# Macaron layer, last stage: the second chunk's attention sums, reciprocals and residual are requested inside the attention stage's last group

## The chip, the cores and the metric

The kernel runs on one core of a Trainium2 chip. The metric is the device time of one execution in microseconds (us), the median of several runs. The core has five engines that run their own instruction streams: TensorE (PE in the profile; PEld is its weight load), VectorE (DVE), ScalarE (ACT), GpSimd (POOL) and SyncE (SP), which here issues every DMA. The engines meet only through semaphores.

## The reference

The input is x, float32, 8 x 1024 tokens of 256 features. The layer adds half of an FFN, then a 16-head causal attention (head size 16), then half of the same FFN again, each on a layer norm of x:

```
x = x + 0.5 * ffn(layernorm(x))
x = x + attn(layernorm(x))          # softmax(q k^T / 4, causal) v, then the output projection
x = x + 0.5 * ffn(layernorm(x))
ffn(y) = y @ W_shared.T + (w0 + w1) * (y @ W_expert.T) + bias
# w0, w1: the two largest of softmax(y @ W_gate), divided by their sum; all experts share W_expert
```

## The kernel before

The program has three stages, each a block of its own; at the end of a block all engines meet at a barrier, and the next block's code starts behind it.

- **Stage A** (`stage_a`) goes over 16 chunks of 512 tokens: first FFN, residual x1, and q, k, v, all stored to scratch in device memory (`scr_x` in the profile is x1).
- **Stage B** (`stage_b`) goes over 32 groups of 4 heads. ACT takes the exponentials, PE forms the scores and the products with v. Beside each head's weighted sum (the numerator) PE makes the softmax's denominator, and both are stored to `scr_o`, 256 KB for each half of a group. The first group and the last stand outside the loop.
- **Stage C** (`stage_c`) goes over the 16 chunks again: attention output = numerator x reciprocal of the denominator (`on`, 128 x 2 x 512), split into a high and a low part (`oh`, `ol`), output projection on PE, residual with x1 (giving x2), layer norm, and the second FFN.

The first seven batches' denominators (112 rows of heads) are final before the last group is. So in stage B's last group SP loads them (`b_den`, L1005), DVE inverts them (L1134), SP stores them to `scr_r` (L1012) and, once they have landed, reads them back spread over partitions (`rden`, L478). A buffer object `First` (here `chunk`) holds what stage C needs of chunk 0: `num` (L471, two DMAs of 256 KB), `rden` (L478, two of 256 KB) and `x1` (L482, 512 KB). DVE forms `on` for chunk 0 still in stage B (L1137).

Stage C's SP stream starts with the same loads for chunk 1 into buffers of stage C (`c_num`, `c_rden`, `c_x`), the last batch's 16 rows of denominators (L1444), and chunk 2's loads into `num`, `rden`. POOL divides chunk 1 (L1470) once these have landed and once chunk 0's `oh` and `ol` are made, since there is one buffer `on`; then POOL makes `ol` of chunk 1 (L1475), and only after that, in its program order, the reciprocal standard deviation of chunk 0's layer norm (L246 to L250). The name `c_x` in the profile stands both for the buffer of x1 and for x2.

In this stage a step c does, on PE: tile 0 of the output projection of chunk c (L173), the transposes of chunk c-1's normalised rows (L268), tiles 1 to 3 of the projection, then the FFN of chunk c-1 (L173, L1297, L1300). ACT's stream begins with a wait for POOL's memset of `c_ffn_ex` (L1463), though the first instruction that reads what it protects is the exponential of step 2 (L1321):

```
act.wait_ge(c_ready, 1)
```

The order of everything is written out by hand; there is no scheduler.

Of the kernel before, what the change touches and what calls it, by code (L numbers as in the profile page):

```python
# [26 lines left out]
P = 128  # L27
B, T, E = 8, 1024, 256
# [3 lines left out]
CHUNK = 512  # L32
TPC = CHUNK // P
NCHUNK = B * T // CHUNK
KC = E // P
# [91 lines left out]
class Arena:  # L127


    def __init__(self, nc, ctx, hold=None):  # L130
        self.nc, self.ctx, self.hold = nc, ctx, hold
# [321 lines left out]
class First:  # L453
# [4 lines left out]
    def __init__(self, ar):  # L458
        self.num = ar.sb("num", [P, KC, CHUNK])
        self.rden = ar.sb("rden", [P, KC, CHUNK])  # L460
        self.on = ar.sb("on", [P, KC, CHUNK])
        self.x1 = ar.sb("x1", [P, TPC, E])
        self.o_loaded = ar.sem("o_loaded")
        self.x1_loaded = ar.sem("x1_loaded")
        self.on_ready = ar.sem("on_ready")
# [401 lines left out]
def stage_b(nc, psum, pairs_of_banks, const, scratch, ahead, chunk):  # L867
    ident, _, zero, *_, hold = const
    with ExitStack() as ctx:
        ar = Arena(nc, ctx, hold)  # L870
# [86 lines left out]
        @block.sync  # L957
        def _(sp):
            def load(g):


                ahead.load(sp, scratch, g.at(1) % NG, qs[g.buf], ks[g.buf], stacked[g.buf])

            def load_v(g):
                i = g.at(1)
                b, gg = i // GPB, i % GPB
                sp.dma_start(vin[:], scratch["v_b"][bass.ds(b, 1), :, :, bass.ds(gg, 1)].rearrange(
                    "a k p g n -> p (a k) (g n)")).then_inc(v_loaded, 16)

            def place_ones():  # L970

                sp.wait_ge(ones_ready, 1)
                for n in range(NBUF):
                    for half in (0, HALF):
                        sp.dma_start(ks[n][half + SROWS:half + SROWS_M, :, :].bitcast(F32),
                                     ones[:]).then_inc(ones_placed, 16)

            def place_m(g):
                sp.wait_ge(m_out, g.at(1, 1))
                for n, half in enumerate((0, HALF)):  # L980
                    sp.dma_start(qs[g.buf][half + SROWS:half + SROWS_M, :, :].rearrange(
                        "r g (i p) -> r (g i) p", p=P).bitcast(F32),
                        mt[n * GH * KT:(n + 1) * GH * KT, :].bitcast(F32)).then_inc(m_placed[g.buf], 16)

            def store(g, half):
                sp.wait_ge(o_out, g.at(2, half + 1))
                sp.dma_start(scratch["o"][bass.ds(g.at(1), 1), :, half].rearrange("a r n -> (a r) n"),
                             o[:, half, :]).then_inc(o_stored[half], 16)

            load_v(Group(0, 0))  # L990
            place_ones()
            place_m(Group(0, 0))

            def step(g, last):
                if not last:
                    if not g.first:
                        sp.wait_ge(s_tile, g.at(TILES))
                    load(g.next(2))
                    sp.wait_ge(vx_ready, g.at(1, 1))
                    load_v(g.next(1))  # L1000
                if last:

                    for half in range(2):
                        sp.wait_ge(o_stored[half], 16 * (NG - GPB))
                    sp.dma_start(den[:], scratch["o_rows"][0:EARLY, D].rearrange("r f n -> r (f n)")).then_inc(den_loaded, 16)  # L1005
                    chunk.load_num(sp, scratch, 0)
                    chunk.load_x1(sp, scratch, 0)
                if not g.first:
                    store(g.next(-1), 1)
                if last:  # L1010
                    sp.wait_ge(r_ready, 1)
                    sp.dma_start(scratch["r"][0:EARLY, :], den[:]).then_inc(r_stored, 16)  # L1012
                else:
                    place_m(g.next(1))
                store(g, 0)

            groups(sp, step)
            sp.wait_ge(r_stored, 16)
            chunk.load_rden(sp, scratch, 0)
            store(Group(0, NG - 1), 1)  # L1020
            for half in range(2):
                sp.wait_ge(o_stored[half], 16 * NG)
# [363 lines left out]
def stage_c(nc, psum, const, io, scratch, chunk):  # L1386
    ident, mhalf, zero, hbias, wh, wl, hold = const
    with ExitStack() as ctx:
        ar = Arena(nc, ctx, hold)
        banks = {"T": psum[0:2], "X": psum[2:4], "S": psum[4:6]}  # L1390
        o_bank = psum[6:8]
        num = [chunk.num, ar.sb("c_num1", [P, KC, CHUNK])]
        rden = [chunk.rden, ar.sb("c_rden1", [P, KC, CHUNK])]
        x1 = [chunk.x1, ar.sb("c_x11", [P, TPC, E])]
        on, on_ready = chunk.on, chunk.on_ready
        o_loaded = [ar.sem(f"c_o_loaded{n}") for n in range(2)]
        x1_loaded = [ar.sem(f"c_x1_loaded{n}") for n in range(2)]
        LOADS = chunk.LOADS
        oh = [ar.sb(f"c_oh{n}", [P, KC, CHUNK], F32R) for n in range(2)]
        ol = [ar.sb(f"c_ol{n}", [P, KC, CHUNK], F32R) for n in range(2)]  # L1400
# [17 lines left out]
        c_ready = ar.sem("c_c_ready")  # L1418
# [4 lines left out]
        @block.sync  # L1423
        def _(sp):
            def load_o(c, turn):

                chunk.load_num(sp, scratch, c, num[turn], o_loaded[turn])
                chunk.load_rden(sp, scratch, c, rden[turn], o_loaded[turn])

            def load_x1(c, turn):  # L1430
                chunk.load_x1(sp, scratch, c, x1[turn], x1_loaded[turn])

            def step(c, parity, o_next, out3, x_next):
                if o_next:
                    sp.wait_ge(on_ready, c * KC + 2 * KC)
                    load_o(c + 3, 1 - parity)
                if out3:
                    ffn.store(sp, io, c - 3, 1 - parity)
                if x_next:
                    sp.wait_ge(x2_ready, c * 2 + 2)  # L1440
                    load_x1(c + 2, parity)

            load_o(1, 1)
            sp.dma_start(den[:], scratch["o_rows"][EARLY:B * H, D].rearrange("h f (q n) -> h (f q) n", n=T * H // P)).then_inc(den_loaded, 16)  # L1444
            load_x1(1, 1)
            sp.wait_ge(on_ready, KC)
            load_o(2, 0)
            sp.wait_ge(r_ready, 1)
            sp.dma_start(scratch["r"][EARLY:B * H, :].rearrange("h (q n) -> (h q) n", n=T * H // P), den[:]).then_inc(r_stored, 16)
            sp.wait_ge(r_stored, 16)  # L1450
            for c in range(3):
                step(c, c % 2, True, False, True)
            turns(sp, 3, NCHUNK - 3, lambda c, parity: step(c, parity, True, True, True))
            step(NCHUNK - 3, (NCHUNK - 3) % 2, False, True, True)
            for c in range(NCHUNK - 2, NCHUNK + 2):
                step(c, c % 2, False, True, False)
            ffn.store(sp, io, LAST, LAST % 2, last=True)
            for turn in range(2):
                sp.wait_ge(ffn.stored[turn], NCHUNK * 8)
# [40 lines left out]

        @block.scalar
        def _(act):
            act.wait_ge(c_ready, 1)

            def high(c, turn):
                if not (isinstance(c, int) and c < 2):
                    act.wait_ge(op_ready, c * TPC - TPC)
                for ch in range(KC):
                    act.wait_ge(on_ready, c * KC + ch + 1)
                    act.copy(oh[turn][:, ch, :], on[:, ch, :]).then_inc(oh_ready, 1)  # L1510

            def step(c, parity, prev2, prev, here, nxt):
                turn = 1 - parity
                fresh = isinstance(c, int) and c < 3
                if prev:
                    ln.act_high(act, c - 1)
                if prev2:
                    ffn.act_exp(act, c - 2)
                if nxt:
                    high(c + 1, turn)  # L1520
                if prev:
                    for t in range(3):
                        ffn.act_tile(act, c - 1, t, turn, fresh)
                if here:
                    ln.act_normalise(act, c, x2[parity], not prev)
                if prev:
                    ffn.act_tile(act, c - 1, 3, turn, fresh)
                if prev2:
                    ffn.act_scale(act, c - 2, parity)

            high(0, 0)
            step(0, 0, False, False, True, True)
            step(1, 1, False, True, True, True)
            step(2, 0, True, True, True, True)
            turns(act, 3, LAST, lambda c, parity: step(c, parity, True, True, True, True))
            step(LAST, 1, True, True, True, False)
            step(NCHUNK, 0, True, True, False, False)
            ffn.act_exp(act, LAST)
# [162 lines left out]
```

## Time and profile before

| | us |
|---|---|
| median of 3 runs | 1317.42 |
| lowest and highest | 1315.37, 1318.98 |
| the profiled execution's own time | 1315.5 |
| its span, first to last instruction | 1313.7 |
| PE busy | 1232.8 (94%) |
| DVE, ACT, POOL busy | 1105.7, 920.8, 434.4 |
| mean granted TensorE clock | 0.971 |

The page gives busy shares over the whole span, but the change concerns some tens of microseconds around the border of stages B and C, at 1114.5 us. There the views in order of time are to be read: the timelines of the engines, the chain of work that ended last, and the table of short windows. In a timeline a row is start, duration, engine, line, operation; in brackets stands how long the engine was idle before and what released it. An SP row's duration is that of issuing, not of the transfer.

### The profile page before, as it was taken

The numbers are of one execution on the slowest core, as the hardware profiler recorded it, in microseconds if no ns is written. First come the engines' busy times: TensorE is split into PE (matmuls) and PEld (weight loads), VectorE is DVE, ScalarE is ACT, GpSimd is POOL, SyncE is SP. The second block draws the span as 40 slices with busy tenths as digits, with TensorE's granted clock in tenths as the row PEclk, the third lists the DMA queues.
The fourth block names the chain that finished last, engine by engine and source line by source line (L and its number), as shares of the span: only waits on it lengthen the run. The fifth ranks groups of instructions, "written<-read, shape, count | busy, mean of one in ns | idle before, by whom it ended". The sixth has DMA issues, their size and how long they took to land. (4 is left out here: it accounts for less than half of the span.)

```text
span 1313.7 us, 36528 instructions
## 1 busy us (share of the span) xinstructions
PE 1232.8 (94%) x9331; PEld 830.1 (63%) x9331; DVE 1105.7 (84%) x3904; ACT 920.8 (70%) x1858; POOL 434.4 (33%) x843
## 2 busy tenths in 40 slices
PE   3999999997999999999999999999999996799996
PEld 3988888875555555555555555555555552699996
DVE  4788888877999999999999999999999994467775
ACT  3666666640787887888888888887888887356664
POOL 3433333301222322322322322322322222577772
PEclk9999999997899999999999999999999999799998
DMA  3366665793464664664664654654654753556651
GB/s 116 129 224 224 224 224 222 241 264 102 77 112 83 101 109 82 104 105 82 109 100 82 109 101 86 109 97 90 109 93 94 105 92 112 189 171 198 197 161 65
DMA packets 121853, 173.74 MB, mean 132 GB/s; under 512 B 44012, under 2 KB 71788, under 8 KB 121804
## 3 DMA queue, kind: packets, MB, share of 16 engines
q1 hardware_dynamic: 121816, 173.30, 56.2%
q8 instruction: 17, 0.28, 0.1%
q14 instruction: 20, 0.16, 0.0%
HBM read 96.08 MB, written 76.02 MB: 131 GB/s over the span
## 5 line engine op out<-in xcount | busy, mean ns | idle before, releaser
L441 DVE CUSTOM_DVE_ANT_0 junk<-banks,mask 128x768 bf16<-128x768 f32 (+7 forms) x1036 | 727.0, 753 | 5.4 <-issue 5.3
L1085 ACT ACTIVATE b_probs<-banks 128x512 f32<-128x512 f32 x1152 | 597.7, 610 | 133.4 <-PE banks L1190 129.4
L1209 PE MATMUL banks<-b_probs,b_vx 128*32 128x512 f32 (+3 forms) x3072 | 308.2, 496 | 4.3 <-POOL b_probs L1045 2.0
L1190 PE MATMUL banks<-qs,ks 50*128 50x512 f32 (+3 forms) x1056 | 308.3, 390 | 0.8 <-ACT b_probs L1085 0.4
L434 PE MATMUL banks<-ks,qs 48*128 48x512 f32 (+3 forms) x1056 | 281.8, 388 | 14.4 <-DVE pm L441 11.1
L434 PEld LDWEIGHTS banks<-ks,qs 48*128 48x128 f32 x1056 | 170.9, 190 | 153.7 <-DVE pm L441 125.5
L166 POOL TENSOR_TENSOR hold_pool<-zero 128x1 f32<-128x1 f32 x192 | 37.0, 193 | 587.3 <-ACT b_probs L1085 444.8
L1190 PEld LDWEIGHTS banks<-qs,ks 50*128 50x128 f32 x1056 | 166.7, 187 | 27.1 <-ACT b_probs L1085 20.8
L1045 POOL TENSOR_SCALAR_AFFINE_SELECT b_probs<-b_probs 128x512 f32<-128x512 f32 x256 | 158.3, 636 | 0.0
L1190 PE MATMUL banks<-b_qs,b_ks 50*128 50x512 f32 (+2 forms) x480 | 142.7, 387 | 0.2
L1209 PEld LDWEIGHTS banks<-b_probs,b_vx 128*32 128x32 f32 x3072 | 70.7, 108 | 109.1 <-issue 80.6
L434 PE MATMUL banks<-b_ks,b_qs 48*128 48x512 f32 (+2 forms) x499 | 128.3, 375 | 3.3 <-DVE pm L441 3.3
L434 PEld LDWEIGHTS banks<-b_ks,b_qs 48*128 48x128 f32 x499 | 78.0, 184 | 68.4 <-DVE pm L441 56.1
L173 PE MATMUL banks<-wh,a_ln_xh 128*128 128x256 f32 (+1 forms) x384 | 113.8, 296 | 5.8 <-DVE a_ln_xl L280 5.8
L173 PE MATMUL banks<-wh,a_ln_xl 128*128 128x256 f32 (+1 forms) x384 | 110.5, 288 | 0.0
L173 PE MATMUL banks<-wl,a_ln_xh 128*128 128x256 f32 (+1 forms) x384 | 110.2, 287 | 0.0
L258 ACT ACTIVATE a_ln_xn<-a_x,a_ln_nbias,a_ln_rstd 128x256 f32<-128x256 f32 x128 | 72.3, 592 | 22.0 <-POOL a_ln_nbias L250 21.6
L441 DVE DVE_READ_ACCUMULATOR2_ANT pm<- 128x1 f32 x1036 | 86.4, 83 | 0.0
L1190 PEld LDWEIGHTS banks<-b_qs,b_ks 50*128 50x128 f32 x480 | 76.5, 184 | 9.7 <-ACT b_probs L1085 7.0
L173 PEld LDWEIGHTS banks<-wh,a_ln_xh 128*128 128x128 f32 x384 | 74.6, 194 | 10.3 <-issue 4.9
L163 DVE MEMSET hold_dve<- 128x1 f32 x662 | 39.1, 59 | 43.9 <-PE banks L434 29.7
L173 PEld LDWEIGHTS banks<-wl,a_ln_xh 128*128 128x128 f32 x384 | 74.7, 195 | 0.7
(118 smaller groups left out, 1941.6 us busy)
## 6 DMA issues: line engine op xcount, KB each, us to landing
scr_qk<-a_qk SPq DMA_DIRECT2D x64, 512.0 KB, 3.0
qs<-scr_qk SPq DMA_DIRECT2D x132, 128.0 KB, 4.5
ks<-scr_qk SPq DMA_DIRECT2D x132, 128.0 KB, 5.1
scr_o<-b_o SPq DMA_DIRECT2D x64, 256.0 KB, 3.5
b_qs<-scr_qk SPq DMA_DIRECT2D x66, 128.0 KB, 3.9
b_ks<-scr_qk SPq DMA_DIRECT2D x66, 128.0 KB, 4.4
a_x<-x SPq DMA_DIRECT2D x16, 512.0 KB, 3.4
scr_x<-a_x SPq DMA_DIRECT2D x16, 512.0 KB, 2.7
```

The source lines that it names most:

```text
L163: dve.memset(self.dve_out[:, col:col + 1], 0.0)
L166: pool.tensor_tensor(self.pool_out[:, col:col + 1], zero[:, 0:1], zero[:, 1:2], ALU.add)
L173: last = pe.matmul(out, a, b, start=(n == 0), stop=(n == len(terms) - 1))
L258: act.activation(self.xn[:, t, :], x[:, t, :], ACT.Identity, scale=self.rstd[:, t:t + 1], bias=self.nbias[:, t:t + 1]).then_inc(self.xn_re ...
L434: last = pe.matmul(bank[:, off:off + w], qs[head_rows(h, SROWS), h // 2, i * P:(i + 1) * P], ks[head_rows(h, SROWS), h // 2, k0:k0 + w], s ...
L441: ins = dve.tensor_tensor_reduce(self.junk[:, u % 2, off:off + w], pair[:, off:off + w], self.mask[:, 2 * BANK - w:2 * BANK], 1.0, 0.0, AL ...
L1045: ins = pool.affine_select(out=blk, in_=blk, compare_op=ALU.is_ge, fill=0.0, base=0, pattern=[[0, GH], [1, P]], channel_multiplier=-1)
L1085: act.activation(probs[:, PROB_BUF[s], h, :], score_bank(g, t, last)[:], ACT.Exp).then_inc(p_ready, 1)
L1190: done = pe.matmul(score_bank(g, t, last)[:, off:off + w], ks[g.buf][head_rows(h, SROWS_M), h // 2, j * P:(j + 1) * P], qs[g.buf][head_row ...
L1209: last = pe.matmul(o_bank[2 * D * h:2 * D * (h + 1), col:col + w], vx[g.buf][:, j, h, :], probs[:, PROB_BUF[src], h, off:off + w], start=( ...
```

## The change

Chunk 1 gets its own buffers and semaphores in `First`, so that they exist in stage B. SP requests its numerators and residual in stage B's last group behind those of chunk 0, and its reciprocals behind those of chunk 0. Stage C's SP stream no longer has these five DMAs. ACT's wait for POOL's memset moves from the head of its stream to the head of step 2.

```
@@ class First, __init__ @@
+        self.num1 = ar.sb("num1", [P, KC, CHUNK])
+        self.rden1 = ar.sb("rden1", [P, KC, CHUNK])
+        self.x11 = ar.sb("x11", [P, TPC, E])
+        self.o_loaded1 = ar.sem("o_loaded1")
+        self.x1_loaded1 = ar.sem("x1_loaded1")
@@ stage_b, sync, last group @@
                     chunk.load_num(sp, scratch, 0)
                     chunk.load_x1(sp, scratch, 0)
+                    chunk.load_num(sp, scratch, 1, chunk.num1, chunk.o_loaded1)
+                    chunk.load_x1(sp, scratch, 1, chunk.x11, chunk.x1_loaded1)
@@ stage_b, sync, after the groups @@
             sp.wait_ge(r_stored, 16)
             chunk.load_rden(sp, scratch, 0)
+            chunk.load_rden(sp, scratch, 1, chunk.rden1, chunk.o_loaded1)
             store(Group(0, NG - 1), 1)
@@ stage_c @@
-        num = [chunk.num, ar.sb("c_num1", [P, KC, CHUNK])]
-        rden = [chunk.rden, ar.sb("c_rden1", [P, KC, CHUNK])]
-        x1 = [chunk.x1, ar.sb("c_x11", [P, TPC, E])]
+        num = [chunk.num, chunk.num1]
+        rden = [chunk.rden, chunk.rden1]
+        x1 = [chunk.x1, chunk.x11]
...
-        o_loaded = [ar.sem(f"c_o_loaded{n}") for n in range(2)]
-        x1_loaded = [ar.sem(f"c_x1_loaded{n}") for n in range(2)]
+        o_loaded = [ar.sem("c_o_loaded0"), chunk.o_loaded1]
+        x1_loaded = [ar.sem("c_x1_loaded0"), chunk.x1_loaded1]
@@ stage_c, sync @@
-            load_o(1, 1)
             sp.dma_start(den[:], scratch["o_rows"][EARLY:B * H, D]...)
-            load_x1(1, 1)
             sp.wait_ge(on_ready, KC)
             load_o(2, 0)
@@ stage_c, scalar @@
-            act.wait_ge(c_ready, 1)
...
             step(1, 1, False, True, True, True)
+            act.wait_ge(c_ready, 1)
             step(2, 0, True, True, True, True)
```

On SP, stage B's last group and the border, before (L1005 is the load of the denominators, L987 the stores of a group's halves, L1012 the store of the reciprocals):

```order
L1005 DMA b_den<-scr_o 112x1024 [waits b_o_stored1,b_o_stored0]
L471 DMA num<-scr_o 128x1x512 x2
L482 DMA x<-scr_x 128x1024
L987 DMA scr_o<-b_o 128x512 [waits b_o_out]
L1012 DMA scr_r<-b_den 112x1024 [waits b_r_ready]
L987 DMA scr_o<-b_o 128x512 [waits b_o_out]
L478 DMA rden<-scr_r 128x1x512 [waits b_r_stored]
L478 DMA rden<-scr_r 128x1x512
L987 DMA scr_o<-b_o 128x512 [waits b_o_out]
L869 UNCONDITIONAL_BRANCH [waits b_o_stored1,b_o_stored0]
```

And now (five lines further down in the file; every buffer of chunk 1 reads as `num`, `rden`, `x` too):

```order
L1010 DMA b_den<-scr_o 112x1024 [waits b_o_stored1,b_o_stored0]
L476 DMA num<-scr_o 128x1x512 x2
L487 DMA x<-scr_x 128x1024
L476 DMA num<-scr_o 128x1x512 x2
L487 DMA x<-scr_x 128x1024
L992 DMA scr_o<-b_o 128x512 [waits b_o_out]
L1019 DMA scr_r<-b_den 112x1024 [waits b_r_ready]
L992 DMA scr_o<-b_o 128x512 [waits b_o_out]
L483 DMA rden<-scr_r 128x1x512 [waits b_r_stored]
L483 DMA rden<-scr_r 128x1x512 x3
L992 DMA scr_o<-b_o 128x512 [waits b_o_out]
L874 UNCONDITIONAL_BRANCH [waits b_o_stored1,b_o_stored0]
```

Three DMAs have come ahead of the store of the reciprocals, and two ahead of the last store of stage B. On SP at the head of stage C, before (L1449 stores the last batch's reciprocals):

```order
L471 DMA c_num<-scr_o 128x1x512 x2
L478 DMA c_rden<-scr_r 128x1x512 x2
L1444 DMA c_den<-scr_o 128x1x128
L482 DMA c_x<-scr_x 128x1024
L471 DMA num<-scr_o 128x1x512 [waits on_ready]
L471 DMA num<-scr_o 128x1x512
L478 DMA rden<-scr_r 128x1x512 x2
L1449 DMA scr_r<-c_den 128x128 [waits c_r_ready]
L471 DMA c_num<-scr_o 128x1x512 [waits on_ready,c_r_stored]
```

And now:

```order
L1451 DMA c_den<-scr_o 128x1x128
L476 DMA num<-scr_o 128x1x512 [waits on_ready]
L476 DMA num<-scr_o 128x1x512
L483 DMA rden<-scr_r 128x1x512 x2
L1455 DMA scr_r<-c_den 128x128 [waits c_r_ready]
L476 DMA num<-scr_o 128x1x512 [waits on_ready,c_r_stored]
```

The last batch's denominators and chunk 2's loads now come first; the wait for the stored reciprocals ahead of chunk 3's loads is still there.

## Rows read from the trace of the kernel before

**Rows 1.** Chain of work that ended last, head of stage C: start, us, what.

```profile
1116.62 7.57 DMA c_rden<-scr_r
...
1124.36 2.48 POOL on L1470 x2
1126.84 2.44 POOL c_ol L1475 x2
```

**Rows 2.** Timeline of PE.

```profile
1129.34 0.58 PE L173 MATMUL banks<-wh,c_oh 128*128 128x256 f32 x1 [7.87 <-POOL c_ol L1475]
...
1134.19 0.56 PE L173 MATMUL banks<-wh,c_oh 128*128 128x256 f32 x1
...
1137.72 0.28 PE L173 MATMUL banks<-wh,c_ol 128*128 128x256 f32 x1
```

**Rows 3.** Timeline of DVE.

```profile
1105.50 1.31 DVE L1137 TENSOR_TENSOR on<-num,rden 128x512 f32<-128x512 f32 x2 [9.84 <-DMA rden<-scr_r]
1115.45 1.29 DVE L1581 TENSOR_TENSOR c_ol<-on,c_oh 128x512 fp32r<-128x512 f32 x2 [8.64 <-ACT c_oh L1510]
...
1123.12 0.28 DVE L239 BATCH_NORM_AGGREGATE c_ln_mv<-c_ln_stats 128x2 f32<-128x6 f32 x3
1124.47 0.95 DVE L1590 RECIPROCAL c_den<-c_den 128x128 f32<-128x128 f32 x1 [1.07 <-DMA c_den<-scr_o]
```

**Rows 4.** Timeline of POOL.

```profile
1106.21 1.09 POOL L1045 TENSOR_SCALAR_AFFINE_SELECT b_probs<-b_probs 128x512 f32<-128x512 f32 x1
...
1129.24 0.20 POOL L246 TENSOR_TENSOR c_ln_nmean<-zero,c_ln_mv 128x4 f32<-128x4 f32 x1
...
1141.76 2.54 POOL L1470 TENSOR_TENSOR on<-c_num,c_rden 128x512 f32<-128x512 f32 x2
```

**Rows 5.** Timeline of ACT.

```profile
1114.80 1.14 ACT L1510 CAST c_oh<-on 128x512 fp32r<-128x512 f32 x2 [3.55 <-POOL c_ffn_ex L1463]
...
1146.51 1.14 ACT L1510 CAST c_oh<-on 128x512 fp32r<-128x512 f32 x2
```

**Rows 6.** Windows: length, busy of PE, PEld, DVE, ACT, POOL, granted clock, DMA share, GB/s.

```profile
1095.00:1097.00 2.00, 1.74 (x20) 0.80 (x20) 0.66 (x1) 2.00 (x5) 1.36 (x3) 1.00 0.97 358
...
1123.00:1125.00 2.00, 0.00 (x0) 0.00 (x0) 0.90 (x6) 0.00 (x0) 0.64 (x1) 0.68 0.56 200
...
1127.00:1129.00 2.00, 0.00 (x0) 0.00 (x0) 0.00 (x0) 0.49 (x1) 2.00 (x2) 0.50 0.52 203
...
1137.00:1139.00 2.00, 2.00 (x17) 2.00 (x17) 1.33 (x4) 0.24 (x1) 1.28 (x2) 0.91 0.76 172
```

**Rows 7.** A later window, same columns.

```profile
1161.50:1190.00 28.50, 28.20 (x238) 27.99 (x237) 21.40 (x81) 16.95 (x39) 22.66 (x28) 1.00 0.62 189
```

**Rows 8.** Timeline of SP.

```profile
1085.21 0.73 SPq L471 DMA_DIRECT2D num<-scr_o  x1
...
1090.98 0.68 SPq L471 DMA_DIRECT2D num<-scr_o  x1
...
1095.69 0.36 SPq L1012 DMA_DIRECT2D scr_r<-b_den  x1
...
1099.79 1.27 SPq L478 DMA_DIRECT2D rden<-scr_r  x2
1111.28 0.34 SPq L987 DMA_DIRECT2D scr_o<-b_o  x1
1114.64 1.29 SPq L471 DMA_DIRECT2D c_num<-scr_o  x2
...
1125.45 0.35 SPq L1449 DMA_DIRECT2D scr_r<-c_den  x1
1131.04 1.27 SPq L471 DMA_DIRECT2D c_num<-scr_o  x2
```

**Rows 9.** The page, groups by line: count, busy, mean ns.

```profile
L1045 POOL TENSOR_SCALAR_AFFINE_SELECT b_probs<-b_probs 128x512 f32<-128x512 f32 x256 | 158.3, 636 | 0.0
```

**Rows 10.** Chain of work that ended last, entry into ACT's loop.

```profile
1153.80 2.56 issue
```

## The prediction

> **What bounds the kernel now.** I read the page first: PE is 94% busy over the span, so a gain has to come from a place where PE waits. The 40 slices show one such place in the second half, around 1110 to 1140 us, the border of stages B and C. There I read the chain of waits, then the timelines engine by engine, then short windows for the clock and the DMAs.
>
> The chain shows what the border's second half hangs on. The last of chunk 1's reciprocals takes 7.57 us from the end of its request until POOL may go on; POOL then divides (2.48 us) and forms `ol` (2.44 us) [rows 1]. PE stood idle 7.87 us until that `ol` was there [rows 2]. One more thing stands behind it on POOL: chunk 0's reciprocal standard deviation, started at 1129.24 [rows 4], though DVE had its variances ready at 1123.12 + 0.28 = 1123.40 [rows 3]. It waited only because POOL works in program order. Chunk 0's normalised rows, their transposes and the first FFN follow from it. So the path through the border is loads of chunk 1, POOL, normalisation, transposes, and from PE's first dense stretch at 1134.19 [rows 2] on PE has work. In the later stage PE is busy 28.20 of 28.50 us [rows 7]: a shift of its start is carried to the end.
>
> **Loads out of the way of POOL.** Chunk 1's products have their data at the stage's start, if the second pair of reciprocals has landed (below). What POOL then waits for is chunk 0's `ol`, since there is one `on`: DVE ends it at 1115.45 + 1.29 = 1116.74 [rows 3]. Division 2.48 gives 1119.3. ACT casts the second half 0.6 later (1.14 for two [rows 5]), and `ol` (2.44, its first half beside that cast) ends at 1121.9. The standard deviation of chunk 0 can start when DVE is through, 1123.40, with a handoff of under 0.1 us at 1123.48. That is 1.6 us after POOL is free, so DVE, not POOL, is late next. Against 1129.24 this is **5.8 us** earlier, and ACT's normalisation, the transposes and PE's dense stretch move by the same: 1134.19 becomes 1128.4.
>
> There is one thing that speaks for a slower POOL: it now divides while DVE does the bias operations behind `ol`. In stage B one POOL selection took 1.09 us beside DVE's products at 1105.50 [rows 3, 4], against 636 ns on average [rows 9], 0.45 more. Two bias operations have two SBUF inputs (L1584, L1586), so twice 0.45 = 0.9, under the cover of 1.6: no term. The Trainium skill (SBUF — State Buffer, "SBUF: two separate sides") says that DVE with two SBUF inputs and GpSimd take one shared port pair as an exclusive lock, the loser fully blocked. The longer selection agrees. By that rule the sum would be the same as long as fewer than four such blocks fall in.
>
> **ACT's wait moved.** ACT's first cast began at 1114.80, released by POOL's memset [rows 5], while SP was running at 1114.64 [rows 8]. At most 0.16 is won; I take **0.1**. In step 2 the wait is satisfied long before and costs nothing.
>
> **The clock.** PE's granted clock was 0.50 from the idle stretch on (0.68 in 1123 to 1125, 0.50 in 1127 to 1129) and came back in 1137 to 1139 (0.91) [rows 6], the levels of 1.2 and 2.4 GHz. So the 18 matmuls of projection tiles 1 to 3 ran at half: 17 intervals from 1134.19 to 1137.72 [rows 2] are 3.53 us. At full clock an instruction comes every 28.20 / 238 = 0.1185 us [rows 7], 2.0 us for the same. That is 1.5 us. With the change PE idles about 0.5 us after its first 24 matmuls, does tile 0 of chunk 1, then waits some 2.5 us for the first transposes. Whether the clock falls in that shorter gap no row tells. The bounds: 1.6 won (with the last transposes) if it does not fall; 0.2 lost if it falls and comes back as late behind dense work as before. I take **0.8**, the middle, and keep both.
>
> **What stage B pays.** SP issues three more DMAs, some 0.7 us each (the numerators' 0.68 [rows 8]), between 1091.7 and the store of the reciprocals at 1095.69 [rows 8]. They fit, as that store waits for DVE's inversion. But their 256 + 256 + 512 KB = 1.05 MB lie in the DMA rings ahead of it. At 358 GB/s, the rate of just this stretch, that is 2.9 us; at 203 GB/s, the rate of the 2 KB rows in stage C, 5.2 us [rows 6]. The read back was requested at 1099.79 [rows 8] and becomes 1102.7 to 1105.0. From that request to DVE's products took 5.7 us (1105.50 [rows 3]), and they take 1.31: they end at 1109.7 to 1112.0. Stage C started at 1114.64 [rows 8], so 2.6 to 4.9 us of slack are left. Chunk 1's two reciprocal loads, 0.52 MB, follow: 2.6 us more at 203 GB/s, so they land at 1111.0 to 1113.3. The stage's last store is issued at 1111.28 [rows 8] and may queue behind them by 0 to 2.0 us, and the barrier waits for it. I take **0.5 lost**, since the stretch itself ran at the fast rate. POOL's division comes later than 1116.7 and does not see them.
>
> **Chunk 3's loads.** These wait for the last batch's reciprocals to be stored, and that stays: DVE's inversion (1124.47 before [rows 3]) can come right behind the aggregates, at 1123.5, its store at 1124.4. Before, store to next load took 1131.04 - 1125.45 = 5.6 us [rows 8], in a ring that was full. Chunk 3's requests so come at 1130.0 or sooner, about 1 us earlier than before, not 5.8. Their 1.05 MB take 5.2 us at 203 GB/s and 1 to 2 us until the first byte, so they land by 1137.0. POOL would like to divide at 1141.76 - 6.6 = 1135.2 [rows 4]; with 2.54 for the division it ends by 1139.5. ACT takes that product at 1146.51 - 6.6 = 1139.9 [rows 5]. So it is covered, barely: nothing in the sum, up to 2 us lost if the store lands as slowly and the loads take the 9.6 us that chunk 1's took from first request to use (1114.64 [rows 8] to 1124.36 [rows 1]).
>
> **Sum.** -5.8 - 0.1 - 0.8 + 0.5 = -6.2 us. The profiled execution took 1315.5 us (span 1313.7 and 1.8 around it), so 1309.3 for one like it. It lies 1.9 under the median of 1317.42, and from the median the sum gives 1311.2; I say 1311.
>
> **Rivals.**
> - *Late reciprocals lengthen stage B.* Both slow rates hold, the closing store queues the full 2.0 us and the clock gives nothing back: -5.9 + 2.0 + 0.2 = -3.7, about 1314. For it: the store's place behind four loads in the new order. Against it: 358 GB/s in that stretch. It would be within 0.3% of before. 14%.
> - *The gain is given back at a later wait.* ACT stood 2.56 us for nothing but issue at its loop's entry [rows 10], and SP stood 5 us between two requests right after its loop (1085.21 to 1090.98 [rows 8]), both where code has just branched. If ACT's stop grows to SP's size, 2.5 us, or chunk 3's loads cost their 2, the gain is about 3.7: 1313.7. 11%. For it: chunk 3's thin cover; against it: nothing at the loop's entry changes but its time.
> - *SP stops twice more in stage B (the slower side).* The mechanism is the same 5.04 us stop between requests, falling among the added straight-line DMAs ahead of the store of the reciprocals. Two such stops, 10.1 us, on 2.6 us of slack make stage B 7.5 longer: -6.2 + 7.5 = +1.3, 1318.7; from 8.8 us of stops on it is slower than before. Against it: ten requests at stage C's head went out without one. 5%. The Trainium skill (Runtime: NRT & Kernel Launch, "Instruction fetch mechanics") says that prefetch is sequential and only a taken branch out of the window stalls; the stop behind the loop agrees, and by that rule this rival does not occur, as the added code has no branch.
> - *The change does not do what it says*, because POOL is held by something besides the loads: its other waits are met at 1116.74, so only 2%, at 1317.
>
> The forecast keeps 68%; the case of a clock that stays full (-7.4, about 1310) is inside it.
>
> **Range and chances.** A measurement of this kernel tells about 0.3%, 4 us, from no change. The forecast's own range is 1309 to 1313, its scatter that of the runs before (1315.37 to 1318.98). 1307.5 to 1315.5 takes in both bounds of clock and store and most of the first two rivals. Faster by over 4 us: nearly all of the forecast and half of the first two rivals, 0.78. Within: 0.17. Slower: 0.05.
>
> **What would show it.** Right: POOL's first division about 2 us after stage C's start instead of 9.7; PE's gap of 7.87 split into one under 1 us and one of 2 to 3; the standard deviation directly behind DVE's aggregates; the interval from stage C's start to the first dense stretch 5.8 us shorter. Clock: 0.50 or 1.00 in that stretch. Stage B: DVE's products at 1108 to 1111 instead of 1105.5, the border at 1114.6 to 1116.6. Wrong: a border later than 1118, a new wait of POOL for chunk 3's `rden` that ACT sees, or a later interval of stage C longer than before.

## The result, and the profile after

| | before | changed |
|---|---|---|
| median, 20 runs each | 1316.53 us | 1314.19 us |
| lowest to highest | 1313.46 to 1318.98 | 1308.61 to 1317.6 |
| profiled span | 1313.7 us | 1312.1 us |

The ratio is 0.9983 with a 95% interval of 0.9975 to 0.9991: 2.3 us faster, where 6.2 were forecast. Two more comparisons of the same kernel (e1, e12 below) gave 0.9970 and 0.9984. The median stands inside the stated range, at its upper part, and partly by luck: the kernel before came out at 1316.53 us in this comparison, 0.9 us under the 1317.42 from which I had reckoned. The gain is 3.9 us short of the forecast.

The requests went where the order showed. SP's timeline of the changed kernel, from stage B's last group to the head of stage C:

```profile
1085.05 6.80 SPq L476 DMA_DIRECT2D num<-scr_o  x2
1091.91 0.44 SPq L487 DMA_DIRECT2D x<-scr_x  x1
1092.40 1.27 SPq L476 DMA_DIRECT2D num<-scr_o  x2
1093.71 0.90 SPq L487 DMA_DIRECT2D x<-scr_x  x1
...
1095.64 0.36 SPq L1019 DMA_DIRECT2D scr_r<-b_den  x1
...
1103.53 2.55 SPq L483 DMA_DIRECT2D rden<-scr_r  x4
1113.69 0.34 SPq L992 DMA_DIRECT2D scr_o<-b_o  x1
1116.35 0.62 SPq L1451 DMA_DIRECT2D c_den<-scr_o  x1
```

Against [rows 8] the store of the reciprocals is issued at the same time, the read back 3.7 us later (2.9 to 5.2 forecast). The stage's last store is issued 2.4 us later than before, and stage C starts at 1116.35 instead of 1114.64.

The timelines of POOL and of DVE at the head of stage C, which answer to [rows 3, 4]:

```profile
1118.44 2.70 POOL L1476 TENSOR_TENSOR on<-num,rden 128x512 f32<-128x512 f32 x2 [1.97 <-DVE c_ol L1586]
1121.09 2.75 POOL L1481 TENSOR_TENSOR c_ol<-on,c_oh 128x512 fp32r<-128x512 f32 x2
1127.31 0.20 POOL L246 TENSOR_TENSOR c_ln_nmean<-zero,c_ln_mv 128x4 f32<-128x4 f32 x1 [3.47 <-DVE c_ln_mv L239]
```

```profile
1118.21 0.29 DVE L1588 TENSOR_SCALAR c_bh<-hbias 128x256 fp32r<-128x256 f32 x1
1118.53 1.46 DVE L1589 TENSOR_TENSOR c_bl<-hbias,c_bh 128x256 f32<-128x256 f32 x1
1120.03 1.26 DVE L1590 TENSOR_SCALAR c_bt<-c_bh,ident 128x256 f32<-128x256 f32 x1
1121.32 1.38 DVE L1591 SCALAR_TENSOR_TENSOR c_brow<-c_bl,ident,c_bt 128x256 fp32r<-128x256 f32 x1
1122.74 1.19 DVE L1592 TENSOR_SCALAR c_twos<-ident 128x128 fp32r<-128x128 f32 x1
1123.96 0.69 DVE L1557 TENSOR_TENSOR c_x<-banks,x 128x512 f32<-128x512 f32 x1
```

POOL has its data: its first division starts 2.1 us after the stage's start, released by DVE's `ol` and not by a DMA. It is then done early and waits 3.47 us for DVE. DVE needs 5.7 us for five bias operations, the last four each about as long as one POOL operation. Before, the same five took 1.9, and DVE then stood idle 1.29 us for PE before its first residual (`c_x`):

```profile
1116.66 0.28 DVE L1583 TENSOR_SCALAR c_bh<-hbias 128x256 fp32r<-128x256 f32 x1
1116.98 0.43 DVE L1584 TENSOR_TENSOR c_bl<-hbias,c_bh 128x256 f32<-128x256 f32 x1
1117.44 0.35 DVE L1585 TENSOR_SCALAR c_bt<-c_bh,ident 128x256 f32<-128x256 f32 x1
1117.83 0.48 DVE L1586 SCALAR_TENSOR_TENSOR c_brow<-c_bl,ident,c_bt 128x256 fp32r<-128x256 f32 x1
1118.35 0.23 DVE L1587 TENSOR_SCALAR c_twos<-ident 128x128 fp32r<-128x128 f32 x1
1119.87 0.69 DVE L1552 TENSOR_TENSOR c_x<-banks,x 128x512 f32<-128x512 f32 x1 [1.29 <-PE banks L173]
```

The chain of waits now leads through these operations and not through `c_rden` [rows 1] (columns: start, us, what):

```profile
1118.53 1.47 DVE c_bl L1589
...
1120.03 1.27 DVE c_bt L1590
...
1121.32 1.39 DVE c_brow L1591
1122.74 1.20 DVE c_twos L1592
1123.96 0.70 DVE c_x L1557
```

PE's timeline and two windows, which answer to [rows 2, 6]. The gap of 7.87 us is now one of 1.16 and one of 4.05. The clock fell again, and came back within the projection's tiles 1 to 3 (0.87 in 1133 to 1135), in this profile sooner after their start than before:

```profile
1124.80 0.36 PE L173 MATMUL banks<-wh,c_oh 128*128 128x256 f32 x1 [1.16 <-DVE c_x L1557]
...
1129.80 2.81 PE L268 MATMUL banks<-ident,c_ln_xn 128*128 128x128 f32 x8 [4.05 <-ACT c_ln_xn L258]
1132.26 0.56 PE L173 MATMUL banks<-wh,c_oh 128*128 128x256 f32 x1
```

```profile
1131.00:1133.00 2.00, 1.98 (x9) 1.72 (x9) 0.59 (x1) 1.17 (x3) 0.56 (x1) 0.50 0.46 112
1133.00:1135.00 2.00, 2.00 (x17) 2.00 (x16) 1.80 (x5) 1.27 (x3) 1.17 (x1) 0.87 0.64 214
```

In stage B two things made the border late. The first shows in a window and in ACT's timeline: PE ran partly at half clock there (1.00 before), and ACT once waited for it:

```profile
1099.00:1103.00 4.00, 3.64 (x20) 1.20 (x20) 0.00 (x0) 2.28 (x6) 0.00 (x0) 0.57 0.96 339
```

```profile
1102.91 6.47 ACT L1093 ACTIVATE b_probs<-banks 128x512 f32<-128x512 f32 x13 [1.72 <-PE banks L1198]
```

The second is POOL's last selection, beside which DVE's later products now fall (1.22 us elsewhere, for two):

```profile
1109.47 0.71 POOL L166 TENSOR_TENSOR hold_pool<-zero 128x1 f32<-128x1 f32 x1 [1.18 <-ACT b_probs L1093]
1110.12 1.68 POOL L1053 TENSOR_SCALAR_AFFINE_SELECT b_probs<-b_probs 128x512 f32<-128x512 f32 x2
```

```profile
1109.43 1.29 DVE L1145 TENSOR_TENSOR on<-num,rden 128x512 f32<-128x512 f32 x2 [13.82 <-DMA rden<-scr_r]
```

For all profiles I read the same distances, each a difference of two rows: from the load of the denominators (`b_den`) to SP's first request of stage C (border); from there to the standard deviation (L246), to the first FFN's bias matmul, and to the end of the span (stage C).

| profile | border | to std. dev. | to first FFN | stage C | ratio to before (95%) |
|---|---|---|---|---|---|
| before | 29.8 | 14.6 | 23.9 | 199.1 | |
| e7: before, bias in B, waits | 30.6 | 15.3 | 23.8 | 200.9 | 1.0006 (0.9991 to 1.0022) |
| e4: before, bias in B | 35.9 | 15.5 | 25.0 | 200.3 | 1.0037 (1.0017 to 1.0058) |
| e9: before, ACT written out | 29.1 | 16.1 | 25.1 | 200.0 | 0.9983 (0.9970 to 0.9996) |
| changed | 31.7 | 11.0 | 19.4 | 195.7 | 0.9983 (0.9975 to 0.9991) |
| e1: changed | 30.8 | 11.0 | 19.9 | 197.0 | 0.9970 (0.9954 to 0.9987) |
| e12: changed | 32.2 | 11.0 | 20.7 | 198.3 | 0.9984 (0.9968 to 1.0000) |
| e3: late products | 30.0 | 11.0 | 19.4 | 195.5 | 0.9971 (0.9952 to 0.9990) |
| e6: POOL after bias | 30.0 | 9.5 | 19.1 | 196.5 | 0.9970 (0.9954 to 0.9985) |
| e2: bias in B | 37.2 | 9.5 | 19.1 | 194.2 | 1.0001 (0.9984 to 1.0019) |
| e5: bias in B, waits | 29.5 | 9.0 | 18.0 | 196.2 | 0.9975 (0.9961 to 0.9989) |
| e8: e5 and e3 | 29.8 | 8.5 | 17.3 | 197.1 | 0.9964 (0.9951 to 0.9978) |
| e11: e8 again | 30.9 | 9.5 | 19.1 | 194.4 | 0.9957 (0.9940 to 0.9974) |
| e10: e8, ACT written out | 29.9 | 9.0 | 18.0 | 195.4 | 0.9961 (0.9945 to 0.9977) |

### The profile page after: what moved, and what is told of

It reads as the page before. It is cut to its first block and busy times, and to the rows that moved or that the text cites. A ratio compares the mean times of both kernels' runs of the same rounds, so it can differ in the third digit from the quotient of the medians.

```text
span 1312.1 us, 36528 instructions
## 1 busy us (share of the span) xinstructions
PE 1233.6 (94%) x9331; PEld 828.8 (63%) x9331; DVE 1109.1 (85%) x3904; ACT 921.3 (70%) x1858; POOL 436.7 (33%) x843
```

## The experiments

Theory A, formed from these rows: DVE and POOL cannot work at once on such operations; since the change has given POOL its data early, its four operations fall beside DVE's bias operations, and DVE's path is 2.2 us longer than I reckoned. The rivals: an accident of one profile (the clock in stage B), or a DVE slow for some other reason.

**e1, the changed kernel again.** No edit.

> The changed kernel once more, for a second profile. Theory A (DVE and POOL block each other in both stages): DVE's five bias operations take 5.7 us again instead of 1.9, its products (L1145) and POOL's last selections overlap again, and the border (SP's first request of stage C) lies 1 us or more later than 1114.6. Theory B (the border moved only because PE ran at half clock from about 1099 to 1103, an accident of the one profile): with the clock at 1.00 there the border comes back to 1115.0 or earlier. Ratio to before 0.997 to 0.999.

1314.25 us against 1317.33. The bias operations took 5.7 us again. Border 30.8: the half clock was there again at the same place (from 14.8 us after the load of the denominators on). The expected overlap of the products with POOL's selections hardly occurred: DVE began them (1112.30) only in the last selection, POOL's two took their usual 1.22 us, and it was DVE whose two took 1.57 instead of 1.29. With the half clock at this place in 3 of 3 profiles of exactly this kernel and in e7's of the other kind, but in none of the ten others, I can tell what it costs (ACT's last exponential ends 24.7 instead of 23.2 us after that load, so 1.6), not whether the change makes it likelier.

**e2, the bias operations in stage B.**

```
                     dve.reciprocal(den[:], den[:]).then_inc(r_ready, 1)
+                    chunk.bias(dve, hbias, ident)     # the five operations, buffers in First
                     dve.wait_ge(chunk.o_loaded, chunk.LOADS)
...
-            bias = Chain(dve, bias_chain, 0)          # and its five operations, stage_c
```

> The changed kernel with DVE's five bias operations moved from stage C's head to stage B's last group, behind the inversion, where DVE idles 13.8 us. Theory A (port lock with POOL's division): DVE's first residual comes 2.2 us sooner after stage C's start (5.3 instead of 7.6 us), the standard deviation 14.6 - 5.8 = 8.8 us after it instead of 11.0, and the time falls by about 2 us against the changed kernel, ratio to before about 0.9967. Theory B (DVE waits for something else, such as semaphores or DMA): the residual stays at 7.6 and the time does not move.

In stage C it did what theory A says: the standard deviation 9.5 us after the start instead of 11.0. But the kernel took 1317.39 us, 3 more than the changed one, because the border had moved to 37.2. POOL's and DVE's timelines of e2 in stage B:

```profile
1089.65 7.55 POOL L1067 TENSOR_SCALAR_AFFINE_SELECT b_probs<-b_probs 128x512 f32<-128x512 f32 x2
1097.18 0.36 POOL L166 TENSOR_TENSOR hold_pool<-zero 128x1 f32<-128x1 f32 x1
```

```profile
1090.02 6.55 DVE L1156 RECIPROCAL b_den<-b_den 112x1024 f32<-112x1024 f32 x1 [0.88 <-DMA b_den<-scr_o]
1096.49 0.23 DVE L480 TENSOR_SCALAR f_bh<-hbias 128x256 fp32r<-128x256 f32 x1
```

Two selections that take 1.22 us took 7.55, until 0.6 us after the end of DVE's inversion, which is about one selection's length, and PE and ACT stood behind them (PE 5.66 us idle, released by POOL). The first bias operation reads nothing that the inversion writes.

**e4, the same edit in the kernel before**, as a control.

> The kernel before, with the bias operations moved to stage B as well. They stood in DVE's idle time and beside no POOL operation there, so theory A says no change (within 0.5 us, ratio 0.9996 to 1.0004). If the operations cost something by themselves (theory C: the move pays whatever POOL does), the time falls by 1 to 2 us here too.

1324.0 us, 6.7 more than before in the median (ratio 1.0037): neither expectation. POOL's two selections took 7.44 us in the same place. So the damage of e2 comes from the move itself.

**e5 and e7, one wait between the inversion and the bias operations**, in the changed kernel and in the one before.

```
                     dve.reciprocal(den[:], den[:]).then_inc(r_ready, 1)
+                    dve.wait_ge(r_ready, 1)
                     chunk.bias(dve, hbias, ident)
```

> As e2, with one wait more: DVE waits for its own inversion to be finished (the semaphore it raises) before the first bias operation. In e2 and e4 one POOL selection lasted through the whole inversion (6.4 us more), as in no kernel where DVE's next instruction was held by a semaphore. Theory A1 (an operation lined up right behind the inversion takes the shared port for it): with the wait POOL's selections are back at 0.6 to 1.3 us, the border at 30 to 31 us after the load of the denominators, the standard deviation 8.8 us after stage C's start, and the time 2 us below the changed kernel's. Theory A2 (the inversion itself blocks POOL, by address or by the place of the selection): the selection stays at 7 us and the time at e2's.

> The kernel before with the bias operations in stage B and the same wait: the control to e4 (which took 6.7 us more than before). Theory A1: within 0.5 us of before. Theory A2: 6 us slower as e4.

e5 took 1312.59 us, e7 1317.79 (ratio 1.0006, no change). POOL's timeline of e5 at the same selections and at the head of stage C:

```profile
1088.79 1.22 POOL L1067 TENSOR_SCALAR_AFFINE_SELECT b_probs<-b_probs 128x512 f32<-128x512 f32 x2
...
1116.44 2.52 POOL L1488 TENSOR_TENSOR on<-num,rden 128x512 f32<-128x512 f32 x2 [1.97 <-DVE c_ol L1598]
1118.92 2.52 POOL L1493 TENSOR_TENSOR c_ol<-on,c_oh 128x512 fp32r<-128x512 f32 x2
1123.31 0.20 POOL L246 TENSOR_TENSOR c_ln_nmean<-zero,c_ln_mv 128x4 f32<-128x4 f32 x1 [1.86 <-DVE c_ln_mv L239]
```

So one wait, which costs DVE nothing, decides over 6 us of POOL's time, and the ratio goes from 1.0001 to 0.9975 and from 1.0037 to 1.0006 with it: A1 holds and A2 falls. The inversion does not hinder POOL; an operation lined up right behind it does, for as long as the inversion runs. And with the bias operations gone from stage C the standard deviation comes at 9.0 us, where the prediction's working has 8.8.

**e6, POOL divides after the bias operations.**

```
             pool.wait_ge(ol_ready, KC)
+            pool.wait_ge(bias_chain, 5)
             divide(1, 1)
```

> The changed kernel, in which POOL starts chunk 1's division only when DVE's bias operations are through. Theory A (exclusive port): the bias operations take 1.9 us instead of 5.7, DVE's first residual comes 5.3 us after stage C's start instead of 7.6; POOL is through with chunk 1 about 9.1 us after the start, the standard deviation follows then (11.0 in the changed kernel), and the time falls by 1.5 to 2 us although POOL does the same work 2 us later. Theory B (DVE slow for another reason): POOL's later start makes the time 0 to 1 us longer.

DVE's and POOL's timelines of e6:

```profile
1118.42 0.43 DVE L1590 TENSOR_TENSOR c_bl<-hbias,c_bh 128x256 f32<-128x256 f32 x1
...
1119.79 0.23 DVE L1593 TENSOR_SCALAR c_twos<-ident 128x128 fp32r<-128x128 f32 x1
1121.30 0.69 DVE L1558 TENSOR_TENSOR c_x<-banks,x 128x512 f32<-128x512 f32 x1 [1.29 <-PE banks L173]
```

```profile
1120.26 2.53 POOL L1476 TENSOR_TENSOR on<-num,rden 128x512 f32<-128x512 f32 x2 [3.90 <-DVE c_twos L1593]
1122.74 2.50 POOL L1481 TENSOR_TENSOR c_ol<-on,c_oh 128x512 fp32r<-128x512 f32 x2
1125.74 0.20 POOL L246 TENSOR_TENSOR c_ln_nmean<-zero,c_ln_mv 128x4 f32<-128x4 f32 x1 [0.50 <-DVE c_ln_mv L239]
```

POOL starts 1.9 us later than it could, and the standard deviation comes 1.5 us sooner than in the changed kernel. The bias operations are back at 0.23 to 0.48 us. The time, 1312.39 us (0.9970), lies below the changed kernel's, but the intervals overlap: the gain is shown in the profile, not by the time.

**e3, DVE's products wait for POOL's last selection; e8 and e11, this and e5 together.**

```
                     dve.wait_ge(chunk.o_loaded, chunk.LOADS)
+                    dve.wait_ge(p_masked, NG * ND)
```

> The changed kernel, in which DVE's products for chunk 0 wait until POOL has made its last selection of stage B. Theory A: POOL's last selections take 0.64 and 1.23 us again instead of 0.64 and 1.68, and its small operation ahead 0.19 instead of 0.71; the border comes 1.0 us earlier, the time falls by about 1. Theory B (the border is late because of the DMA backlog or of PE's clock): the border does not move, or moves with the clock alone.

> e5 and the late products of e3 together: neither stage has DVE and POOL on two-input operations at once. Theory A: 2 us below the changed kernel by the bias operations and up to 1 more where the products met POOL's last selections; ratio to before 0.9955 to 0.997. Otherwise equal to e3 (0.9971).

> e8 once more on the same chip as the changed kernel: a difference of 1.5 to 2 us to it if DVE's 2 us carry through to the end; 0 to 1 if they are lost at the loop's entry. Stage C's first FFN 17.3 to 18.0 us after its start, as in e5 and e8.

> The changed kernel a third time, to be compared with e11 on the same chip: bias operations 5.7 us long again, first FFN 19.4 to 19.9 us after stage C's start, ratio to before 0.997 to 0.998.

e3: 1313.4 us, ratio 0.9971; beside e1's 0.9970 on the same chip that is no difference, where about 1 us was expected. Its selections took 0.64 and 1.22 us and its border came at 30.0. But the half clock's 1.6 us are missing in its profile too, and e1 had 1.22 without the edit. In the two other profiles of the changed kernel the selections took 1.68, which with the small operation ahead of them is 1.0 us in the first and 0.5 in e12; the products meet them in some executions only. e8 took 1311.95 us (0.9964) and e11, the same kernel, 1311.32 (0.9957). e12, the changed kernel on e11's chip, took 1314.88 (0.9984). The difference, 3.6 us, is more than the 1.5 to 2 that I expected, with intervals that overlap (0.9940 to 0.9974 and 0.9968 to 1.0000). Two expectations on the distances missed: the first FFN came 19.1 us after stage C's start in e11 (17.3 to 18.0 expected) and 20.7 in e12 (19.4 to 19.9). e8's kernel has the lowest ratios that were measured, about 5 us under before, but its intervals overlap those of e5 and e6, and e11's overlaps e12's. As with e6, what keeping DVE and POOL apart gives is shown in the profiles and only likely by the times.

**e9 and e10, ACT's loop of stage C written out**, in before and in e8.

```
-            turns(act, 3, LAST, lambda c, parity: step(c, parity, True, True, True, True))
+            for c in range(3, LAST):
+                step(c, c % 2, True, True, True, True)
```

> The kernel before with ACT's loop over chunks 3 to 14 of stage C written out, so that ACT does not branch there. In nine profiles ACT stood 2.6 to 4.4 us at the loop's entry between two normalisations (issue), and TensorE's clock then fell in seven of them. If that stop is the code fetch behind the branch and lies on the path, it goes, and the time falls by 2.5 to 5 us (ratio about 0.997). Rival: written-out code stops for its fetch somewhere else, or the loss is made up later: no change.

> e8 (bias operations in stage B, late products) with ACT's loop written out as well. If the stop swallows part of what the earlier start of stage C's work brings, this gains more over e8 than e9 does over before, 3 to 6 us; if the two are independent, the same 2.5 to 5. Ratio to before 0.992 to 0.994.

e9 took 1314.63 us (0.9983), e10 1312.03 (0.9961, as e8); 2.5 to 5 us were expected of e9 over before, and as much or more of e10 over e8. ACT's timeline of e9:

```profile
1156.51 1.09 ACT L258 ACTIVATE c_ln_xn<-c_x,c_ln_nbias,c_ln_rstd 128x256 f32<-128x256 f32 x2 [3.42 <-issue]
```

The stop is still there, between the same two normalisations, with no branch near. My reason for it, the branch, falls. The DMA records say more: in each of the 14 profiles a single 8 KB packet on a queue of the kind `instruction` (q14) ends within the stop, 1.3 us before ACT goes on (before: 1155.04, ACT at 1156.35; e9: 1155.18 and 1156.51). So it looks like a fetch of ACT's code at a fixed place, in a loop or not; no run here moved that place. It lasted 2.56 us in the profile of before [rows 10], 3.3 to 3.6 in the three other profiles of that kind, and 2.9 to 4.4 in the ten others. e9's profile does not show where its 2 us come from: stage C is 200.0 us long in it. That stays open.

## Why the prediction was wrong

**The step that failed: "DVE is late next, at 1123.48".** The path behind POOL was right (POOL waits for DVE's variances), but I took DVE's time from a trace in which POOL had stood idle beside it. I had the lock in hand, saw one selection longer by 0.45 us [rows 4, 9], and put it at no term: I reckoned it as a delay of POOL, which had 1.6 us of cover, with two operations affected. What the runs showed: DVE is the one that loses, four of its five operations lose, and each loses 0.9 to 1.0 us, since it lasts about as long as a POOL operation. That is 3.8 us (5.7 against 1.9). DVE's only cover was the 1.29 us for which it had stood waiting for PE. Two waits of 0.16 us fell away besides (ACT's at the head and a second one of DVE for PE), so 2.2 us were left at the standard deviation, which came 11.0 us after the stage's start instead of 8.8. The term of 5.8 us became 3.6 (14.6 to 11.0). e2, e5, e6, e8, e10 and e11, which keep the two apart, have 8.5 to 9.5, so 5.1 to 6.1 us: the working holds where its premise does. This is the cause shown best, by two different edits. (The 14.6 is itself the lowest of its kind: e7, e4 and e9 have 15.3 to 16.1.)

The Trainium skill (SBUF — State Buffer, "SBUF: two separate sides") calls the port pair an exclusive lock: whichever of the two operations starts first has it for the whole instruction, and "the other fully blocks". The sizes in the trace agree: DVE's four operations each end 0.1 to 0.3 us behind one of POOL's. By that sentence either engine may lose, and the question to ask of every cover was DVE's, not only POOL's. On DVE's side the passage names, beside two SBUF inputs, an operation "in a 2-port perf mode", which my count of two left out; whether L1590 (`c_bt`) and L1592 (`c_twos`), with one SBUF tensor as input, ran in such a mode no row shows.

**The border.** I forecast 0.5 us for the last store's place behind `rden`. In the first pair that did not occur: from the last store to stage C it took 2.7 us in the changed kernel (1113.69 to 1116.35) and 3.4 before [rows 8]. Over all profiles it took 2.5 to 4.4 with the new order (mean 3.1, ten profiles) and 2.6 to 3.4 with the old (mean 2.9, four); the 4.4 is e11's, in which loads were still moving (193 GB/s) when the store was requested, so such a wait can occur. The border was 0.9 to 2.3 us later in the three profiles of the changed kernel than in before's. Two causes have their rows: PE's half clock, 1.6 us in all three, and DVE's products beside POOL's last selections, 1.0 in the first and 0.5 in e12. The second is a cost of the change (the products came at 24.8 instead of 20.7 us after the load of the denominators). Whether the first is one stays open; the six variants that have the new order of requests and neither cause have a border of 29.5 to 30.9, near before's 29.8, so the new order by itself costs little. SP's added requests went out without a stop of their own in all ten profiles that have them.

**ACT's wait.** Right: ACT's first cast starts with SP's first request now (1116.35, both), where it had been 0.16 later [rows 5, 8].

**The clock.** It fell in the shorter gap too. In the first pair it looks as forecast: from the standard deviation to the first FFN it took 23.9 - 14.6 = 9.3 us before, 19.4 - 11.0 = 8.4 after; 0.9 won, 0.8 forecast. But that was luck: e1 and e12, the same kernel, have 8.9 and 9.8, and e7, e4 and e9, of before's kind, 8.5, 9.5 and 9.0. The means are 9.0 and 9.1, so the profiles show no gain from the clock; the forecast's lower bound was nearer. (The middle of its bounds, 1.6 and -0.2, is 0.7 and not 0.8.)

**Chunk 3's loads.** Right: requested at 1129.66 (1130.0 or sooner forecast), and POOL divides chunk 3 at 1138.99 directly behind its small operations, with no wait for a DMA. (From 1114.64 to 1124.36 are 9.7 us, not the 9.6 of the prediction; nothing hangs on it.)

**"A shift of its start is carried to the end".** Only in part. Over the profiles of the before kind stage C is 199.1 to 200.9 us long (mean 200.1, four profiles), over the changed kernel and e3 195.5 to 198.3 (mean 196.6), over the five with the change and the bias operations in stage B 194.2 to 197.1 (mean 195.4). The first FFN comes earlier by 4.6 and 6.1 us in the means, stage C ends earlier by 3.4 and 4.6. So 1.2 to 1.5 us are given back behind the first FFN. In the first pair of profiles most of it is ACT's stop: ACT's exponential of chunk 0 was 2.8 us earlier than before, that of chunk 1 only 1.7, the stop being 3.64 instead of 2.56 us; from there to the end the distance stays at 1.7 to 1.9. Over all profiles the stop differs by 0.35 us between the kinds, so in that pair it was mostly chance. Where the rest goes is not settled.

The ledger of the sum for the first pair of profiles, in us: -5.8 and -0.1 became -3.6 together, since the distances are counted from SP's first request; -0.9 is the clock's in this pair; +0.5 for the store became +1.9 for other reasons; and +1.2 is given back later. That is -1.4, and with the 0.2 by which stage B's last group began earlier it is the -1.6 between the two spans. The three measured comparisons say -2.2, -4.0 and -2.1. With DVE and POOL kept apart and the premise so restored (e5, e6, e8, e10, e11), the ratios give gains of 3.3 to 5.7 us. The forecast of 68% for one sum was too sure: of the rivals, "the gain is given back" and "late reciprocals" both had a gain of 3.7, nearer the measured one, but they named the wrong places, and none of them named DVE.

## What to carry to other kernels

When an engine gets its data earlier, look at what the engines next to it do in the time into which its work now falls: a duration read beside an idle neighbour is a lower bound, and on VectorE and GpSimd both sides' covers have to be checked. Keep a block of short DVE operations on SBUF out of POOL's way by place or by one wait. And behind a long DVE operation, let the next one wait on a semaphore if POOL has work meanwhile.

## What the runs showed of the hardware that I had not expected

- A DVE operation lined up behind a 6.55 us inversion kept POOL from its selection for the whole inversion (7.55 and 7.44 us for two selections that take 1.22). With one semaphore wait between the two DVE operations it took 1.22. The inversion alone never blocked POOL.
- Beside POOL's two-operand operations (1.35 us each) DVE's operations of 128 x 256 took 1.26 to 1.46 us instead of 0.35 to 0.48, and those with one SBUF tensor as input were as slow (`c_bt`, L1590: 1.26 for 0.35; `c_twos`, L1592, 128 x 128: 1.19 for 0.23), while POOL's were only 0.1 us longer.
- Straight-line code stopped too: ACT stood 3.42 us at the same instruction with its loop written out, and in all 14 profiles an 8 KB instruction packet ended 1.3 us before ACT went on.
